# Experts' logits from eight extra columns of the value and output projections, and a new order of work over a batch

## The diff under test

The layer norm's mean and gamma are folded into the router's weight, once, at the start of layer 1: `center_mat` times the gate weight scaled by gamma gives eight columns, which stand beside the value weight as `wide1[:, 0, 128:136]`. The same eight columns, multiplied through the output weight and its LoRA pair, stand beside the output weight as `wide1[:, 1, 128:136]`. The value projection then also gives the share of x in the logits, the output projection that of the attention; VectorE adds the two (`raw_logit`), multiplies by the reciprocal deviation and adds a bias row (`logits`). The transposes of the tokens (`turn_tokens`), their copy (`copy_tokT`) and the matmuls with the gate weight (`route`) are gone.

Four tiles of 136 columns don't fit in one bank of 512, so the value and the output projection, their copies and additions are done in two halves of two tiles. `between` and the order of VectorE's work over a batch are new, as are most of the waits that guard `misc`; `xbo` has two buffers. The pieces of GpSimd's work are reordered too.

```diff
+            def gate_weights():
+
+                setup = unit[1][:, 0, :]
+                pe.wait_ge(gated_done, 1)
+                nc.tensor.matmul(setup[:, 0:EXPERTS], center_mat[:], gated[:], start=True, stop=True)
+                nc.tensor.matmul(setup[:, EXPERTS:2 * EXPERTS], columns[:, 1:2].to_broadcast([P, P]), gateT[:],
+                                 start=True, stop=True).then_inc(setup_ready, 1)
+                keep_busy(4)
+                pe.wait_ge(setup_copied, 3)
+                gate_in = wide1[:, 0, P:WIDE]
+                nc.tensor.matmul(setup[0:RANK, 2 * EXPERTS:3 * EXPERTS], loraB[:, 3, :], gate_in, start=True, stop=True)
+                nc.tensor.matmul(setup[:, 3 * EXPERTS:4 * EXPERTS], columns[:, 2:3].to_broadcast([P, P]), gate_in,
+                                 start=True, stop=True).then_inc(setup_ready, 1)
+                keep_busy(4)
+                pe.wait_ge(setup_copied, 4)
+                nc.tensor.matmul(setup[:, 4 * EXPERTS:5 * EXPERTS], w1[:, 3, :], gate_in, start=True, stop=False)
+                nc.tensor.matmul(setup[:, 4 * EXPERTS:5 * EXPERTS], loraA[:, 3, :], gateB[:], start=False, stop=True) \
+                    .then_inc(setup_ready, 1)
+
+            keep_busy(4)
+            pe.wait_ge(setup_copied, 2)
+            gate_weights()
+            keep_busy(24)
             pe.wait_ge(abs_all_done, 1)
-            pe.wait_ge(setup_copied, 2)
             nc.tensor.matmul(misc[:, 0:P], abs_all[:].to_broadcast([P, P]), ident[:], start=True, stop=True) \
                 .then_inc(abs_row_ready, 1)
...
             def project(b, n):
+
                 pe.wait_ge(x2T_copied, b + 1)
-                if n == 0 and not early(b, 1):
+                if n == 0 and early(b, 2) and not early(b, 1):
                     pe.wait_ge(part_done[1][1], b + 1)
-                nc.tensor.matmul(misc[:] if n else work(b, 1), w1T[:, n, :], x2T[:], start=True, stop=True).then_inc(qk_ready[n], 1)
-
-            def values(b):
-                if is_first(b):
-                    pe.wait_ge(part_done[0][1], 1)
+                elif n == 0 and not early(b, 1):
+                    pe.wait_ge(attn_done, HALVES * (b - 1))
+                dst = misc if n else work(b, 1)
+                nc.tensor.matmul(dst, w1T[:, n, :], x2T[:], start=True, stop=True).then_inc(qk_ready[n], 1)
+
+            def values_at(b, half):
+                return unit[2][:, half, 0:2 * WIDE] if early(b, 1) else misc[:, 0:2 * WIDE]
+
+            def values(b, half):
+
+                if early(b, 1):
+                    pe.wait_ge(setup_copied, 3)
+                elif half:
+                    pe.wait_ge(v1_part_copied, 2 * b + 1)
                 else:
                     pe.wait_ge(bound_max, b + 1)
-                for t in range(NT):
-                    last = nc.tensor.matmul(work(b, 1)[:, t * P:(t + 1) * P], x2T[:, t * P:(t + 1) * P], w1T[:, 2, :],
-                                            start=True, stop=True)
-                last.then_inc(v1_ready, 1)
+                for i in range(2):
+                    t = 2 * half + i
+                    last = nc.tensor.matmul(values_at(b, half)[:, i * WIDE:(i + 1) * WIDE], x2T[:, t * P:(t + 1) * P],
+                                            wide1[:, 0, :], start=True, stop=True)
+                last.then_inc(v1_part_ready, 1)
 
...
             def turn_out(b, half):
+
                 if half == 0 and is_last(b):
-                    pe.wait_ge(y1_done, b)
-                elif half == 0 and near_last(b):
-                    pe.wait_ge(v1_copied, b + 2)
+                    pe.wait_ge(place1_done, 2 * b)
                 elif half == 0:
-                    pe.wait_ge(xqT_copied, b + 3)
+                    pe.wait_ge(v1_part_copied, 2 * (b + 2))
+                elif is_last(b):
+                    pe.wait_ge(attn_done, HALVES * b + 1)
                 elif near_last(b):
                     pe.wait_ge(place1_done, 2 * b)
                 else:
-                    pe.wait_ge(part_done[0][1], b + 3)
+                    pe.wait_ge(part_done[1][1], b + 3)
                 pe.wait_ge(oT_copied, HALVES * b + half + 1)
                 for t in range(NT):
                     last = nc.tensor.transpose(misc[:, t * P:(t + 1) * P], oT[:, half, t * P:(t + 1) * P], ident[:])
                 last.then_inc(oN_ready, 1)
 
             def turn_attn(b):
+
+                if b < BATCH - 2:
+                    pe.wait_ge(part_done[0][1], b + 3)
                 pe.wait_ge(attn_done, HALVES * (b + 1))
                 for t in range(NT):
                     last = nc.tensor.transpose(misc[:, t * P:(t + 1) * P], attn[:, t, :], ident[:])
                 last.then_inc(attnT_ready, 1)
 
-            def project_out(b):
-                pe.wait_ge(attnT_copied, b + 1)
-                for t in range(NT):
-                    last = nc.tensor.matmul(misc[:, t * P:(t + 1) * P], attnT[:, t * P:(t + 1) * P], w1T[:, 3, :],
+            def project_out(b, half):
+
+                if half:
+                    pe.wait_ge(y1_part_done, 2 * b + 1)
+                else:
+                    pe.wait_ge(setup_copied, 5)
+                    pe.wait_ge(attnT_copied, b + 1)
+                for i in range(2):
+                    t = 2 * half + i
+                    last = nc.tensor.matmul(misc[:, i * WIDE:(i + 1) * WIDE], attnT[:, t * P:(t + 1) * P], wide1[:, 1, :],
                                             start=True, stop=True)
-                last.then_inc(proj_ready, 1)
-
-            def turn_tokens(b):
-                if is_last(b):
-                    pe.wait_ge(y1_done, BATCH)
+                last.then_inc(proj_part_ready, 1)
+
+            def count(b):
+
+                if b < BATCH - 2:
+                    pe.wait_ge(attn_done, HALVES * (b + 1) + 1)
                 else:
-                    pe.wait_ge(attn_done, HALVES * (b + 1) + 1)
-                pe.wait_ge(token_done, b + 1)
-                for t in range(NT):
-                    last = nc.tensor.transpose(misc[:, t * P:(t + 1) * P], rows[:, t, 0:P], ident[:])
-                last.then_inc(tokT_ready, 1)
-
-            def route(b):
-                pe.wait_ge(tokT_copied, b + 1)
-                for t in range(NT):
-                    last = nc.tensor.matmul(misc[:, t * EXPERTS:(t + 1) * EXPERTS], tokT[:, t * P:(t + 1) * P], gateT[:],
-                                            start=True, stop=True)
-                last.then_inc(logits_ready, 1)
-
-            def count(b):
-                if isinstance(b, int) and b >= BATCH - 3:
-                    pe.wait_ge(below_done, b + 1)
-                else:
-                    pe.wait_ge(ffn_scaled, b + 4)
+                    pe.wait_ge(y1_part_done, 2 * (b + 1))
                 pe.wait_ge(onehot_done, b + 1)
...
-                if v == 1 and prep:
+                if v == 0 and prep:
                     turn_x2(b + 1, 1 - par)
-                elif v == 2 and prep:
+                elif v == 1 and prep:
                     project(b + 1, 1)
-                elif v == 3 and prep:
+                elif v == (3 if prep else 2) and post:
+                    turn_out(b - 1, HALVES - 1)
+                elif v == 4 and prep:
                     project(b + 1, 0)
-                elif v == 4 and post:
-                    turn_out(b - 1, HALVES - 1)
-                elif v == 5 and post:
+                elif v == (6 if prep else 3) and post:
                     turn_attn(b - 1)
-                elif v == 6 and post:
-                    project_out(b - 1)
-                elif v == 7 and prep:
-                    bound_scores(b + 1)
-                elif v == 8 and prep:
-                    values(b + 1)
+                elif v in ((7, 8) if prep else (4, 5)) and post:
+                    project_out(b - 1, v - 7 if prep else v - 4)
                 elif v == 9 and ahead:
                     turn_xq(b + 2)
-                elif v == 10:
+                elif v == 10 and ahead:
+                    feed(b + 2)
+                elif v == 11 and prep:
+                    bound_scores(b + 1)
+                elif v in (12, 13) and prep:
+                    values(b + 1, v - 12)
+                elif v == 14 and prep:
                     turn_out(b, 0)
-                elif v == 11 and post:
-                    turn_tokens(b - 1)
-                elif v == 12 and post:
-                    route(b - 1)
-                elif v == 13 and ahead:
-                    feed(b + 2)
-                elif v == 14 and post:
+                elif v == 12 and is_last(b):
+                    count(b - 1)
+                elif v == 13 and is_last(b):
+                    turn_out(b, 0)
+                elif v == 15 and post and prep:
                     count(b - 1)
 
...
-            def finish_attn(b):
-                dve.wait_ge(proj_ready, b + 1)
+            def add_attn(b, par, half):
+
```

(204 more changed lines are left out.)

84 lines of the change are left out of this document (45 added, 39 removed).

## The computation

```python
# x: (8, 512, 128), float32; every layer is post-norm
x = layernorm(x + attn0(x))                      # causal, one head, no bias
x = layernorm(x + int8_linear(x))                # one scale over the whole of x
# layer 1 attention, 16 heads of 8, LoRA of rank 16 beside each of the four weights
q, k, v = (x @ W.T + x @ A.T @ B.T / 16 for W, A, B in ...)
out = softmax(q @ k.T * 8 ** -0.5) @ v
x = layernorm(x + out @ Wo.T + out @ Ao.T @ Bo.T / 16 + bo)
# mixture of 8 experts, capacity 256, on the 4096 tokens in their order
tokens = layernorm(x, ln_gamma, ln_beta)
logits = tokens @ gate_weight.T                  # (4096, 8)
probs = softmax(logits); top1 = argmax(logits)
rank = position of the token among those of its expert, over all batches
keep = rank < 256; slot = where(keep, rank, 0)
dispatch[top1, slot] += tokens * keep
expert_out = gelu(dispatch @ wi) @ wo
x = layernorm(x + probs[top1] * keep * expert_out[top1, slot])
```

## Baseline

| | us |
|---|---|
| median of 3 runs | 468.84 (468.21 to 471.51) |
| the profiled execution's own time | 469.2 |
| its span | 467.4 |
| TensorE busy (matmuls) | 406.6 (87% of the span) |
| ScalarE busy | 306.1 (65%) |
| VectorE busy | 264.2 (57%) |
| GpSimd busy | 136.5 (29%) |
| granted TensorE clock, mean | 0.967 of full speed |

### Its profile

One profiled execution on the slowest core, in us unless ns is written; L12 is line 12 of the kernel. 1 busy time (PEld: TensorE's weight loads), 2 busy tenths in 40 slices (PEclk: granted clock), 3 DMA queues, 4 the chain that ended last, 5 costly groups with the idle time before them and its releaser, 6 DMA issues.

```text
span 467.4 us, 9325 instructions
## 1 busy us (share of the span) xinstructions
PE 406.6 (87%) x3026; PEld 209.9 (45%) x3026; DVE 264.2 (57%) x937; ACT 306.1 (65%) x412; POOL 136.5 (29%) x175
## 2 busy tenths in 40 slices
PE   5999999863888898999999899899899799689990
PEld 4778787642222243243243233233233233477980
DVE  0377776755243577478476578577567155520552
ACT  2656574001798888889888888888888998012330
POOL 6021122123000122522522513513413322640675
PEclk9999999987799999999999999999999999979995
DMA  7492000026596196196196087088086000005850
GB/s 207 106 314 66 22 0 2 2 107 117 99 186 82 45 180 94 65 196 105 67 195 105 28 202 116 33 193 125 17 208 111 12 1 25 4 25 117 230 167 31
DMA packets 38315, 46.83 MB, mean 100 GB/s; under 512 B 7632, under 2 KB 28004, under 8 KB 36464
## 3 DMA queue, kind: packets, MB, share of 16 engines
q1 hardware_dynamic: 36208, 42.99, 42.9%
q0 software_dynamic: 2048, 3.07, 2.0%
HBM read 28.26 MB, written 20.02 MB: 103 GB/s over the span
## 4 chain that ended last, share of the span: by engine, by line
PE 62%; DVE 10%; issue 9%; ACT 8%; SPq 5%; POOL 3%; DMA 2%; POOLq 0%; DVEq 0%; ACTq 0%
PE pv L870 18%; PE unit L836 10%; ACT probs L1541 7%; PE misc L731 4%; PE unit L997 3%; PE unit L555 3%; PE unit L616 2%; PE unit L594 2%; PE misc L764 2%; PE misc L776 2%; PE misc L793 2%; PE misc L739 2%; SPq L387 2%; DMA oT<-in_L_attn_x 2%; PE unit L603 1%
## 5 line engine op out<-in xcount | busy, mean ns | idle before, releaser
L1541 ACT ACTIVATE probs<-unit 128x1024 f32<-128x1024 f32 x256 | 246.1, 1021 | 51.9 <-PE unit L836 49.1
L870 PE MATMUL pv<-probs,v 128*32 128x512 f32 x1024 | 138.2, 608 | 0.8 <-issue 0.6
L836 PE MATMUL unit<-stack_q,stack_k 32*128 32x512 f32 x512 | 66.1, 502 | 26.7 <-ACT probs L1541 18.0
L836 PEld LDWEIGHTS unit<-stack_q,stack_k 32*128 32x128 f32 x512 | 25.2, 184 | 80.5 <-issue 78.4
L1668 POOL DMA_INDIRECT dispatch<-rows,slot x32 | 32.4, 1012 | 27.5 <-DVE slot L1334 15.3
L870 PEld LDWEIGHTS pv<-probs,v 128*32 128x32 f32 x1024 | 20.7, 108 | 33.7 <-issue 29.1
L1652 POOL TENSOR_TENSOR rstd_t<-eps_t,half_power 128x4 f32<-128x4 f32 x8 | 8.4, 1055 | 91.2 <-DVE eps_b L1255 91.2
L555 PE MATMUL unit<-ident,identb 128*128 128x256 bf16 x230 | 29.3, 287 | 1.2 <-DVE abs_all L1109 0.4
L1041 DVE TENSOR_REDUCE neg_max<-unit 128x1 f32<-128x128 f32 (+3 forms) x32 | 15.6, 487 | 18.7 <-PE unit L595 18.0
L555 PEld LDWEIGHTS unit<-ident,identb 128*128 128x128 bf16 x230 | 23.1, 103 | 6.3 <-DVE norm_f_moments L283 0.6
L290 POOL TENSOR_SCALAR norm_f_eps<-norm_f_moments 128x4 f32<-128x4 f32 x8 | 1.8, 226 | 77.4 <-DVE norm_f_moments L283 77.4
(11 more groups left out here) (194 smaller groups left out, 647.4 us busy)
## 6 DMA issues: line engine op xcount, KB each, us to landing
stack_k<-parts_dram_k SPq DMA_DIRECT2D x56, 128.0 KB, 5.3
stack_q<-parts_dram_q SPq DMA_DIRECT2D x56, 128.0 KB, 8.6
parts_dram_k<-parts_k SPq DMA_DIRECT2D x8, 512.0 KB, 2.8
parts_dram_q<-parts_q SPq DMA_DIRECT2D x8, 512.0 KB, 2.8
dispatch<-empty_row SPq DMA_DIRECT2D x1, 2080.0 KB, 13.8
oT<-in_L_attn_x SPq DMA_DIRECT2D x8, 256.0 KB, 4.6
wi<-in_L_ffn_wi SPq DMA_DIRECT2D x8, 256.0 KB, 3.4
wo<-in_L_ffn_wo SPq DMA_DIRECT2D x8, 256.0 KB, 3.3
```

Of the source, the lines that this page charges most:

```text
L836: last = nc.tensor.matmul(score_bank(par, u, j), stack_k[rows, par, g, mt * P:(mt + 1) * P], stack_q[rows, par, g, :], start=True, stop=no ...
L870: last = nc.tensor.matmul(pv[QUAD * j:QUAD * (j + 1), :], v1[:, par, mt, g * HPG + j, :], probs[:, (2 * v + j // 2) % DEPTH, j % 2, :], st ...
L1541: nc.scalar.activation(probs[:, w % DEPTH, :, :], unit_of(par, w)[:], ACT.Exp).then_inc(exp1_done, 1)
```

## Expected

The prediction took TensorE as the limit, with short idle times. From 468.8 us it took 8.4 over seven batches and 2 at the end, and added 0.5 for folding: 459 us, 8 in 10 between 449 and 470.

## On the chip

Run time went up by 3.4%.

The changed kernel takes 485.61 us (median; 483.28 to 492.31), the kernel before 468.52 us in the same runs: 3.4% slower, ratio 1.034 (95% interval 1.026 to 1.041). The profiled execution after took 483.28 us, with a span of 481.5 us against 467.4. It is the fastest of the change's four, so its trace accounts for 14 of the 17 us.

The account below looks back on a forecast made before the run.

Parts of the forecast that it names:

- evener steps: Layer 1's attention: projections spread beside empty steps help a batch fall from 35.4 us towards 33; 1.2 us gained expected.
- the sum: Whole kernel: 468.8 us less 8.4 over seven batches, less 2 at the end, plus 0.5 for folding, giving 459.
- The values' wait: Each attention batch: the second half of the values waits for a copy behind the choice of experts; no separate size.
- way to a slower kernel: Batch's second half: VectorE holds `misc`, TensorE stalls, batches take 37 us, kernel 477; over 1% slower had chance 0.13.
- The folding: Before layer 1: folding the gate weight costs about 0.5 us, once.
- TensorE's saving: Each batch: routing matmul, about 1 us, and transposes, about 0.6, leave TensorE; eight extra columns give back about 0.1.
- ScalarE's floor: Each attention batch: ScalarE needs 32.7 us for 32 exponentials of 1.021 us, within a batch of 35.4 us.
- The tail: End of layer 1: 3.1 us leave the chain; ranks wait behind tokens and norm, output halves alternate, so 2 us stay.

## Looking back

### Why the prediction was wrong

The forecast was 459 us, 10 us faster, from less TensorE work and evener steps. It measured 485.6 us, 17 us slower, outside the range of 449 to 470 us. In the traces, batches 0 to 6 of the attention became 8.7 us longer, where 8.4 us were to be won; the start of layer 1 cost 4.0 us, where 0.5 was put; and the last batch and all behind it became 1.4 us longer, where 2 were to be won.

**The main cause** is where the change put three pieces of work, not the eight columns. The queries of the next batch were projected and split too late, the copy of the first half of the values stood behind the choice of the experts, and the folding of the gate weight stood ahead of the scale of x. With the columns and halves kept, but the queries projected at step 2 and split right behind the keys, the first half of the values copied ahead of the choice, and the gate weight folded after the first int8 matmuls, the kernel took 472.1 us, ratio 1.003 (1.000 to 1.006) to the kernel before, against 1.034 for the change as it was. No run took the queries' edit or the moved folding alone.

**The step that failed: a chain was missing from the sum.** The prediction added up TensorE, ScalarE and VectorE, and left out the DMAs that carry the next batch's queries and keys to DRAM and back into stacks, about 20 us from the queries' split to the last landing. It took the new order, which spreads the pieces, for a gain alone. The projection of the queries moved from step 3 to step 4 and their split behind a normalization and a quantization: the split ended 15 us into the batch, not 12.5. 15.0 us, 20.0 us to the landing and 1.8 us of flag read and branches are 36.8 us, and the batch looked at took 36.79. The flag was read 0.09 us behind the last landing in five of seven batches; before, the landing had 1.0 to 3.3 us to spare in six of seven. In batch 0, 3.4 us longer than before, it is the same chain: the queries of batch 1 were split 17.4 us into it and not 14.9. With the queries projected at step 2 and split right behind the keys, and the values' copy ahead of the choice, the landing had 1.7 to 4.9 us to spare in all seven, and the kernel took 478.7 us; with the copy ahead of the choice alone it took 490.5. The profile names this wait badly: it gives ScalarE or "issue", since TensorE waits for the stacks' semaphore ahead of the flag read, long before the matmul.

**The values' wait was seen and under-priced.** The prediction said that the second half of the values waits for a copy behind the choice, and put no wait of its own in the sum. It was 1.6 to 1.8 us in each of batches 1 to 5. That copy and the stacks end nearly together, so neither can be taken away alone. With the keys loaded earlier alone the kernel took 482.1 us, 3.5 less than the change, with intervals that overlap; with the copy moved ahead alone 490.5, 4.9 more (TensorE then stood 3.65 us at the scores of one batch); with both 475.2, 10.5 less. The prediction's way to a slower kernel, in which VectorE's pile in the second half of a batch stalls TensorE at the values, the ranks and the next first transpose, had the right sign, with 477 us too small. Of its three stalls the trace shows the one at the values alone, and batches 1 to 6 took 36.4 us on average, not 37.

**The folding cost 4 us and not 0.5.** It stood ahead of the matmul that spreads the largest value over the partitions. TensorE waited 3.05 us for GpSimd's `gated`, which stood behind a norm; the granted clock went to half (1.2 GHz) at 87.3 us; three small pairs of matmuls, with ScalarE's copies between them, and 24 filler matmuls followed the wait. The scale was started 5.06 us after its input was there, where before it was 0.06. Without the 24 fillers alone the kernel took 482.6 us, with an interval that overlaps the change's. With the folding moved, on top of the queries' and values' edits, it took 472.1 us against 478.7; the first scores came 7.7 us earlier in the traces, of which 1.3 lie ahead of the folding. The Trainium skill says in "TensorE: Matmul & The Clock Gate", Part 1, that the default state is throttled and activity releases it. By that rule the wait for GpSimd brings the slow filler about; the trace agrees, with a mean granted clock of 0.50 from 84.5 to 94.8 us in the kernel without the fillers, a stretch that begins within such a wait (82.3 to 85.4 us).

**TensorE's saving was smaller than the sum had it.** The sum had 1.5 us less of TensorE's work in a batch, with 0.1 us for the eight columns; in batch 5 its busy time fell by 1.07 us. The mis-sized term is the columns and halves. A matmul grew from 288 to 305 ns, but the larger part is that each projection now runs in two halves. Before, the whole one took 1.09 us until the next scores:

```profile
243.24 1.16 PE L739 MATMUL misc<-w1T,x2T 128*128 128x128 f32 x8
244.33 0.50 PE L836 MATMUL unit<-stack_q,stack_k 32*128 32x512 f32 x4
```

After it, a half took 0.66 us (332.81 to 333.47 in the change's trace), the two together 1.32. For the value and the output projection that is 0.47 us in a batch, against 0.99 and 0.59 us taken away with the routing matmuls and the transposes.

**The order gave the rest back.** With the three pieces moved, batch 0 to batch 7 took 253.3 us in that kernel's trace against 249.0 before. Of these 4.4 us 3.4 lie in the last of the seven, where TensorE stopped for 2.06 us ahead of scores with no wait that the profile names, and the granted clock was at half right after (361.4 to 364.8 us). In batches 1 to 5 of the same trace, by medians, the five steps around the turn of the batch took 2.6 us more than before, and the other eleven 2.0 us less. At that turn, in the change's trace, TensorE waits 0.61 us for VectorE's copy of the attention's output (`oT`), and the copies of `oT` and `x2T` come behind the slots and weights:

```profile
308.27 0.18 DVE L1386 RECIPROCAL rows<-gate_sum 128x4 f32<-128x4 f32 x1
308.37 0.68 DVE L1281 COPY oT<-pv 128x512 f32<-128x512 f32 x1
308.96 0.68 DVE L1204 COPY x2T<-misc 128x512 f32<-128x512 f32 x1
```

```profile
308.03 0.51 PE L882 MATMUL unit<-stack_q,stack_k 32*128 32x512 f32 x4
309.14 1.06 PE L918 MATMUL pv<-probs,v 128*32 128x512 f32 x8 [0.61 <-issue]
```

This last point is read from the trace; no run took that order away alone.

**ScalarE's floor was mis-sized.** 32 times 1.021 us, 32.7 us, was taken for the least that a batch can take. The windows show 30.8 us busy for 33 instructions, and steps in which two exponentials take 1.87 us: they overlap by 0.086 us each on average (1.021 less 1.87 / 2). From these figures the least is 16 times 1.87 us, 30 us. ScalarE still sets the pace of the light steps of 1.87 us, where TensorE waits for it; but a batch of 36.79 us with 30.78 us of ScalarE busy was not held by it as a whole. "ScalarE: Activation LUTs" of the Trainium skill, under "What ACT_TABLE_LOAD costs", has back-to-back instructions overlap by about 93 ns; the trace has 86 on average.

**The tail.** 2 us were to be won at the end. From the last matmul with the values to the last slots it took 15.34 us against 16.16, 0.8 won: the choice ended 3 us earlier, but the slots now waited for the tokens and the norm, as the prediction had it, and for two halves. Batch 7 took 0.6 us more up to that last matmul, with the granted clock at half from 377.5 to 384.3 us, and from the last slots to the experts' first matmul it was 11.1 us against 9.7, with the clock at half from 425.3 to 432.1, under the filler that stands there; before, the half clock ran from 409.6 to 416.4, of which only the last 2.6 us lay behind the last slots (413.86).

### What to carry to other kernels

Before work is reordered within a loop, each chain that runs into the next turn has to be priced from end to end, DMAs included: where in the turn it begins, how long it takes, and how much room it has at the wait that ends it. Room of 1 to 3 us in a batch, which no list of busy engines shows, was what this change used up. Where two limits end close to each other, an edit to one of them can show little, or even a loss, as here with 3.5 us won and 4.9 us lost; the run that tells is the one that lifts both. Set-up that only the late part of a layer needs belongs behind the first step that something waits for.

### What the runs showed of the hardware

- The same idle time of TensorE went with a lower clock when it lay elsewhere. With the copy of the values moved ahead, its waits for that copy fell from 9.0 to 1.4 us and those at the scores that the profile calls "issue" rose from 6.5 to 14.1 us (120 to 360 us), with up to 3.65 us in one piece. The mean granted clock fell to 0.91 to 0.95 in five of six batches, against 0.95 to 1.00 in the change, and TensorE's busy time rose by 10.4 us over these batches while its idle time stayed within 1 us. That longer pieces of idle time brought the lower clock about is read from this one pair of traces.
- TensorE stopped in the middle of eight matmuls of the probabilities with the values, 2.97 us in one case (190.65 to 193.61 us in that same run), with no semaphore to wait for. In the trace of the DMAs, instruction packets of 16 KB and 8 KB ran just then, while the stack loads filled the queues; they ended at 192.24. In the kernel before, such a stop of 0.56 us (to 254.72) and one of 1.72 us ahead of scores (to 184.85) also ended 1.3 to 1.4 us behind the end of such packets. With the three pieces moved there was one of 1.83 us (to 287.10), 1.6 us behind. But some 40 such packets ended between 125 and 400 us of each trace, and most brought no stop. That TensorE's instructions came late because of the loads is a guess from this; no run tested it.
- From the read of a flag to the first matmul behind its two branches TensorE needed 1.5 to 2.0 us in the change's trace, and up to 2.5 us in the one with the copy moved ahead: 0.31 us the read, and the rest the program's branches and semaphore increments.
